# A four-layer graph network on one core: edge endpoints and weights picked by one-hot products in the message scatter, two tables read later, a constant row kept in PSUM

## The chip, the cores and the metric

The kernel runs on one core of one Trainium2 chip. The metric is the device time of one execution in microseconds (us); the kernel before takes 3303.75 us, the median of 3 runs (3297.28 to 3305.84). Five engines of the core work from queues of their own and wait for each other by semaphores: TensorE (PE), VectorE (DVE), ScalarE (ACT), GpSimd (POOL), which here issues every gather and scatter by a list of row numbers (indirect DMAs), and SyncE (SP), which issues the plain DMAs.

## What is computed

There are 100000 nodes of 128 features and 25000 edges (`src`, `dst`, a weight), sorted by `dst`. Four layers follow each other, each with a row normalisation and relu ahead of it:

```python
edge_index = jnp.stack([src, dst])
deg = jnp.maximum(jax.ops.segment_sum(jnp.ones(dst.shape, jnp.float32), dst, num_segments=100000), 1.0)
deg_isqrt = deg ** (-0.5)
h = jnp.maximum(_layernorm(x, axis=-1), 0.0)
x = x + _L0_gnn_ref(h, src, dst, L0_gnn_W, L0_gnn_b)      # [h, max over h[dst] per src] @ W.T + b
h = jnp.maximum(_layernorm(x, axis=-1), 0.0)
x = x + _L1_gnn_ref(h, edge_index, ...)   # edge features [h[src], h[dst]], two batch norms over the edges, sum per dst
h = jnp.maximum(_layernorm(x, axis=-1), 0.0)
x = x + _L2_gnn_ref(h, deg_isqrt[:, None], src, dst, L2_gnn_W1, L2_gnn_W2)   # messages per edge, sum per dst, + h @ W1, leaky, unit length
h = jnp.maximum(_layernorm(x, axis=-1), 0.0)
x = x + _L3_gnn_ref(h, src, dst, edge_weight, ...)        # x[src] * coef summed per dst, two products
return x
```

## The kernel before

**Tiles.** Nodes go in 196 blocks of 512 rows (`BLOCKS`), a tile of 128 partitions by 4 rows (`G`) of 128 features each; two blocks are a pair, 98 pairs (`PAIRS`). Edges go in 49 chunks of 512 (`CHUNKS`), also 128 by 4; an indirect DMA moves 128 rows, so a chunk takes 4 of them per table, 196 in all.

**Stages.** All engines but GpSimd meet at the end of each (`phase_end`). *index*: DVE sorts the edges by `src` and by `dst`, makes tables of positions, segment ends and counts, and SP writes lines of them to memory and reads them back shifted. Also, a table `payload` of 25000 rows of four numbers (`src`, `dst`, weight, nothing) is written to memory (L1354). *layer0*: first all nodes (`dense1_*`), while GpSimd gathers the 196 tiles of edge rows (L540) and writes the first 34 of 49 chunks of the map `row_of` (`map_ends`, L552: where the last row of a node's segment lies). Then the edges: DVE normalises the rows of a chunk and scans them for the maximum of a segment (L513), PE turns and multiplies (L612, L620), ACT copies the product into one of four slots `messages` (L602), DVE adds the counts (L584), and GpSimd adds the slot's rows to `state` (`scatter0_pool`, L632). A slot is written again when the scatter of four chunks earlier has landed. *layer1a*: the nodes' part of layers 2 and 3 for all 98 pairs (`dense2_*`), and woven into it, one chunk per two pairs, the first product of the edge layer (`layer1a_*`). *layer1b*, *layer1c*: the second product with its batch norm, and the sums over `dst`. *layer2* and *layer3*: the messages of the last two layers, per chunk.

**What sets the order.** Each engine's queue is written out by `run_steps(count, stages)`: in step n it emits each stage for item n − lag, in the order of the list. In layer1a a stage with three numbers, `(odd or even step, lag, stage)`, is emitted in every second step. Every queue runs in order, so an instruction behind a waiting one waits too, DMAs on SP and GpSimd included.

**GpSimd in layer1a** (`layer1a_pool`) does, per chunk: `fields`, four gathers of payload rows by the sorted order of `dst` (L810); `tables`, three small copies that spread them into `src_t`, `weight_t`, `dst_t` (L816 to L818); `gather_src` and `gather_dst`, four gathers each of `state` rows by these tables (L827, L837); and in the first 15 chunks `late_map`, the other 15 chunks of `map_ends` (L552). SP moves the gathered `dst` rows on to memory (`spill`, L804), which waits for the gather; node rows are loaded and results stored by the same queue (L649, L656, L662). After the last chunk GpSimd reads the map: `find_rows_pool`, 196 gathers of single numbers `src_row_t` (L561), which only layer2's gathers (`gather_of`, L1067) use. Layer2's gathers also wait for `ends2_stored`, the end of layer1c.

**The constant row.** What layer 3 gives for a node without edges is the same row for every node. It is made once in PSUM bank 7, copied to the SBUF tile `quiet` (L1575) and added to every block by `final_x` (L725); ACT's squares in layer1a write their unused output in turn to the tile `square` and to bank 7 (`scrap`, L757).

## Time and profile before

| | us |
|---|---|
| median of 3 runs (lowest, highest) | 3303.75 (3297.28, 3305.84) |
| the profiled execution | 3298.23 |
| its span in the profile | 3296.4 |
| busy: POOL / DVE / ACT / PE | 2377.8 / 2217.2 / 1773.6 / 1765.4 |
| stage index (0 to 308) | 308 |
| layer0, nodes (308 to 744) | 436 |
| layer0, message scatter (744 to 1110) | 366 |
| layer1a (1110 to about 2120) | about 1010 |
| layer1b and layer1c (about 2120 to 2310) | about 190 |
| wait for the map, then layer2 (2310 to 2780) | 470 |
| layer3 (2780 to the end) | 516 |

The profiled execution lies 1.8 us outside its span and 5.5 us under the median. The profile names each instruction by engine, line and tile. Busy time counts an engine's own work; an indirect DMA counts on POOL for the time in which GpSimd writes its descriptors. PEclk is TensorE's granted clock as a share of full speed (2.4 GHz); 0.5 is its lower level, 1.2 GHz. GpSimd is busiest over the span, but the stages have different limits, so each is read by itself.

### The profile page before, as it was taken

The page shows a single profiled execution, that of the slowest core. Times are in us where ns is not written, and L with a number is a line of the kernel's source. Part 1 is how long each engine was busy: PE and PEld are TensorE (multiplying, and loading weights), DVE is VectorE, ACT ScalarE, POOL GpSimd, SP SyncE. Part 2 cuts the span into 40 slices and gives each one's busy share as a digit, 9 for nine tenths or more (in the row PEclk, how much of TensorE's full clock was granted, in tenths as well). Part 3 has the DMA queues.
Part 4 walks back from the last instruction along what each step waited for, and adds up shares of the span by engine and source line. Part 5 has one row for each costly group of instructions (what it writes and reads, how often), then busy time and mean ns, then how long its engine had stood idle before and what let it go on. Part 6 is the DMA issues. An engine that isn't in the chain of part 4 may idle for free.

```text
span 3296.4 us, 39840 instructions
## 1 busy us (share of the span) xinstructions
PE 1765.4 (54%) x8759; PEld 1312.2 (40%) x8759; DVE 2217.2 (67%) x8157; ACT 1773.6 (54%) x5706; POOL 2377.8 (72%) x2314
## 2 busy tenths in 40 slices
PE   0101999994333255556666666664066663554453
PEld 0101766663333244444554544323055553332231
DVE  6631888884333378889999999768088886433332
ACT  0001999994333256667777777773077775322221
POOL 4776777778888777777777777777755553777777
PEclk9999999996555567777777777785578887655556
DMA  6334999975554376666666666338144453322222
GB/s 226 97 86 159 299 305 290 256 210 57 54 55 49 65 189 165 177 186 220 208 212 221 201 209 220 108 105 283 39 108 118 121 124 83 92 82 85 86 86 65
DMA packets 379389, 494.51 MB, mean 150 GB/s; under 512 B 72071, under 2 KB 200637, under 8 KB 379154
## 3 DMA queue, kind: packets, MB, share of 16 engines
q1 hardware_dynamic: 288210, 389.28, 37.7%
q0 software_dynamic: 90944, 102.70, 16.4%
q8 instruction: 74, 1.21, 0.2%
q14 instruction: 161, 1.32, 0.1%
HBM read 247.13 MB, written 246.22 MB: 150 GB/s over the span
## 4 chain that ended last, share of the span: by engine, by line
POOL 30%; DVE 20%; issue 17%; ACT 13%; DMA 10%; PE 6%; SPq 3%; ACTq 0%; DVEq 0%; POOLq 0%
ACT na_h L277 7%; POOL src_row_t L561 7%; POOL rows_ab L1067 7%; POOL out_x L1226 6%; POOL state L632 5%; DMA state<-rows_ab,end_t 4%; DVE nd_stat L238 4%; DVE xin L715 4%; DMA out_x<-feat_cd 3%; DVE ne_stat L238 3%; POOL feat_b L524 2%; POOL feat_cd L524 2%; DVE feat_cd L725 2%; ACT feat_a L452 2%; ACT feat_cd L452 1%
## 5 line engine op out<-in xcount | busy, mean ns | idle before, releaser
L1067 POOL DMA_INDIRECT rows_ab<-state,src_row_t x392 | 393.6, 1004 | 270.1 <-ACT na_h L277 119.5
L787 PE MATMUL bank<-m1w,feat_a 128*128 128x128 f32 x1568 | 292.1, 347 | 211.2 <-DVE feat_b L696 140.1
L787 PEld LDWEIGHTS bank<-m1w,feat_a 128*128 128x128 f32 x1568 | 277.1, 260 | 273.5 <-issue 242.3
L632 POOL DMA_INDIRECT state<-rows_ab,end_t x196 | 304.4, 1553 | 59.8 <-issue 47.9
L238 DVE BATCH_NORM_STATS2 ne_stat<-rows_ab 128x6 f32<-128x128 f32 x392 | 85.2, 280 | 370.3 <-DMA rows_ab<-state,src_row_t 369.8
L827 POOL DMA_INDIRECT rows_o<-state,src_t x196 | 207.0, 1056 | 100.2 <-issue 90.7
L837 POOL DMA_INDIRECT rows_o<-state,dst_t x196 | 231.1, 1179 | 59.7 <-issue 59.4
L561 POOL DMA_INDIRECT src_row_t<-row_of,src_t x196 | 219.4, 1119 | 65.0 <-issue 65.0
L261 ACT ACTIVATE ne_small<-ne_small,eps_col 128x4 f32<-128x4 f32 (+1 forms) x147 | 43.4, 295 | 388.9 <-DVE ne_small L256 388.9
L277 ACT ACTIVATE na_h<-xin,nd_small 128x128 f32<-128x128 f32 x528 | 249.3, 744 | 0.5 <-DVE nd_small L270 0.5
L810 POOL DMA_INDIRECT pay<-payload,idx_dst x196 | 202.1, 1031 | 61.5 <-issue 59.5
L552 POOL DMA_INDIRECT row_of<-end_rows,end_t x196 | 194.6, 993 | 64.4 <-issue 64.4
L540 POOL DMA_INDIRECT hidden<-e_rows,idx_src x196 | 195.3, 996 | 63.4 <-issue 59.5
L1226 POOL DMA_INDIRECT out_x<-rows_o,end_t x196 | 196.1, 1001 | 59.7 <-issue 59.1
L620 PE MATMUL bank<-wneigh,feat_b 128*128 128x128 f32 x392 | 99.0, 432 | 198.3 <-DVE feat_b L513 198.3
L926 PE MATMUL bank<-feat_ends,e1s 128*128 128x512 f32 x98 | 94.7, 1067 | 191.0 <-issue 179.2
L465 PE MATMUL bank<-ident,na_h 128*128 128x128 f32 (+1 forms) x784 | 129.2, 288 | 79.0 <-ACT na_h L277 73.1
L620 PEld LDWEIGHTS bank<-wneigh,feat_b 128*128 128x128 f32 x392 | 84.8, 319 | 217.4 <-DVE feat_b L513 217.4
L1287 PE MATMUL bank<-ident,na_h 128*128 128x128 f32 x196 | 52.5, 420 | 221.4 <-DVE na_h L1246 221.4
L778 PE MATMUL bank<-ident,na_h 128*128 128x128 f32 (+1 forms) x784 | 147.2, 322 | 39.3 <-DVE na_h L690 39.3
L725 DVE TENSOR_TENSOR feat_cd<-xin,quiet 128x512 f32<-128x512 f32 x196 | 126.4, 683 | 56.0 <-DMA out_x<-feat_cd 56.0
L1208 PE MATMUL bank<-m1w,feat_a 128*128 128x128 f32 x392 | 102.1, 351 | 113.6 <-DVE feat_b L1104 113.6
(226 smaller groups left out, 6602.8 us busy)
## 6 DMA issues: line engine op xcount, KB each, us to landing
state<-rows_o SPq DMA_DIRECT2D x244, 260.0 KB, 4.0
state<-xin SPq DMA_DIRECT2D x195, 256.0 KB
out_x<-feat_cd SPq DMA_DIRECT2D x195, 256.0 KB
rows_ab<-state SPq DMA_DIRECT2D x131, 260.0 KB, 4.5
xin<-in_x SPq DMA_DIRECT2D x131, 256.0 KB, 4.8
mask<-mask_line SPq DMA_DIRECT2D x196, 128.0 KB, 3.3
xin<-state SPq DMA_DIRECT2D x98, 256.0 KB, 2.7
xin<-state SPq DMA_DIRECT2D x64, 260.0 KB
```

Of the source, the lines that this page charges most:

```text
L238: last = v.bn_stats(self.stat[0:parts, t % 4, at * G + g, :], rows[0:parts, g, 0:P])
L277: last = nc.scalar.activation(out[0:parts, g, :], rows[0:parts, g, 0:P], ACT.Relu, bias=self.small[0:parts, t % 4, 6, col:col + 1], scale= ...
L540: pool.indirect_dma_start(out=slice_of(hidden, c * G + g, P), out_offset=None, in_=e_rows, in_offset=index_of(idx_t[0][:, :], c, g), bound ...
L552: pool.indirect_dma_start(out=row_of, out_offset=index_of(end_t[:, 1, :], c, g), in_=end_rows[:, c * G + g:c * G + g + 1], in_offset=None, ...
L561: pool.indirect_dma_start(out=src_row_t[:, c * G + g:c * G + g + 1], out_offset=None, in_=row_of, in_offset=index_of(src_t[:, :], c, g), b ...
L632: pool.indirect_dma_start(out=state, out_offset=index_of(end_t[:, 0, :], c, g), in_=messages[c % 4][:, g, :], in_offset=None, compute_op=A ...
L787: last = nc.tensor.matmul(banks[2 + b % 2][0:n, g * P:(g + 1) * P], feat_a[:, b % 2, g * P:g * P + n], W["m1w"][:, :], start=True, stop=True)
L810: pool.indirect_dma_start(out=pay[:, c % 4, g, :], out_offset=None, in_=payload, in_offset=index_of(idx_t[1][:, :], c, g), bounds_check=em ...
L827: pool.indirect_dma_start(out=ends_s[:, s, g, :], out_offset=None, in_=state[0:N, :], in_offset=index_of(src_t[:, :], c, g), bounds_check= ...
L837: pool.indirect_dma_start(out=ends_d[:, s, g, :], out_offset=None, in_=state[0:N, :], in_offset=index_of(dst_t[:, :], c, g), bounds_check= ...
L1067: pool.indirect_dma_start(out=rows_ab[:, s, g, 0:width], out_offset=None, in_=source, in_offset=index_of(src_row_t[:, :], c, g), bounds_ch ...
L1226: pool.indirect_dma_start(out=out, out_offset=index_of(end_t[:, 1, :], c, g), in_=rows_o[:, s, g, 0:P], in_offset=None, bounds_check=nmax, ...
```

## The change

Three parts, and what follows from them.

1. *Picking instead of payload gathers.* `payload`, `fields` and `tables` go. In the index stage the edge table is turned into an SBUF tile `edge_table`: 128 columns of the edge array's rows as partitions, two halves k, each with 98 values of `src` and 98 weights. For each edge in `dst` order its original position is split into a column (0 to 255, written to memory as `column_line`) and a row (`row_t`). In the message scatter of layer0, per chunk: SP loads the columns of 512 edges into all 128 partitions; ACT makes two one-hot tiles from them (`square_off`: (column − p)², then `one_hot`: relu(1 − that)); PE multiplies each 128 edges by both halves of the table (8 matmuls of 196 columns); DVE picks from each product the value at the edge's row by a compare, a multiply and a sum (8 `scalar_tensor_tensor` with `accum_out`), which gives `src_f` and `weight_t`. `dst_t` comes straight from the sorted keys. After the last chunk DVE makes `src_t` of `src_f`.
2. *The map is read beside the row gathers.* In layer1a GpSimd's third group of a chunk is now `map_step`: the first 15 chunks write the map as before, the other 34 read it (`find_rows`). The last 15 chunks of the read stand behind layer1a.
3. *The constant row in PSUM.* After the scatter DVE copies `quiet` back to bank 7; `final_x` adds bank 7, and the squares' unused output goes to `quiet`.

The diff, cut to its core:

```diff
@@ index stage, SyncE
-            sp.wait_ge(pack_ready, 1)
-            sp.dma_start(payload[0:FULL * 2 * P, :].rearrange("(r f) w -> r (f w)", f=2 * P),
-                         pack[0:FULL, :, :].rearrange("p f w -> p (f w)")).then_inc(pack_out, 16)
...
+            sp.wait_ge(columns_ready, 1)
+            sp.dma_start(column_line[0, :].rearrange(line_view, h=2, q=P),
+                         sort_spare[:, 1, :].rearrange("q (h p) -> q h p", h=2)).then_inc(columns_out, 16)
@@ index stage, VectorE
-            v.tensor_copy(pack[:, :, 0], keys[:, 0, :])
-            v.tensor_copy(pack[:, :, 1], keys[:, 1, :])
-            v.tensor_copy(pack[:, :, 2], weights_in[:, :]).then_inc(pack_ready, 1)
...
             v.wait_ge(key_ready, 1)
+            link(v.tensor_scalar(tmp_i[:, 0, :], result[:, 1, :].bitcast(I32), 2 * P - 1, None, ALU.bitwise_and))
+            v.tensor_copy(sort_spare[:, 1, :], tmp_i[:, 0, :]).then_inc(columns_ready, 1)
...
+            link(v.drain())
+            v.drain().then_inc(table_ready, 1)
             v.wait_ge(neighbours_in, 64)
...
+            v.wait_ge(fields_turned, 1)
+            v.tensor_copy(dst_t[:, :], banks[3][:, 0:TILES])
+            v.tensor_copy(edge_table, banks[4][:, 0:4 * EROWS].rearrange("p (k w) -> p k w", k=2)).then_inc(fields_taken, 1)
             v.wait_ge(before_in, 64)
@@ message scatter of layer0
             for s in range(4):
                 sp.wait_ge(dense_out[s], 16 * len(range(s, BLOCKS, 4)))
             sp.sem_inc(state_stored, 1)
-            for c in range(4, CHUNKS):
-                masks(c)
+            for c in range(CHUNKS):
+                columns_in(sp, c)
+                if c >= 4:
+                    masks(c)
...
+        def columns_in(sp, c):
+            if c >= 4:
+                wait(sp, pick_squared, c - 3)
+            sp.dma_start(columns[c % 4], column_line[0:1, c * ROW:(c + 1) * ROW].to_broadcast([P, ROW])
+                         ).then_inc(e_kept[c % 4], 16)
...
+            def square_off(c):
+                a.wait_ge(e_kept[c % 4], columns_landed(c))
+                if c >= 2:
+                    wait(a, pick_mm, c - 1)
+                for k in range(2):
+                    last = nc.scalar.activation(hot[c % 2][k], columns[c % 4], ACT.Square, bias=pick_cols[:, k:k + 1])
+                last.then_inc(pick_squared.sem, 1)
+            def one_hot(c):
+                wait(a, pick_squared, c + 1)
+                for k in range(2):
+                    last = nc.scalar.activation(hot[c % 2][k], hot[c % 2][k], ACT.Relu, bias=pick_cols[:, 2:3], scale=-1.0)
+                last.then_inc(pick_ready.sem, 1)
...
+            def rows(c):
+                wait(p, pick_ready, c + 1)
+                if c == 0:
+                    wait(p, d1_ready, BLOCKS)
+                if c >= 2:
+                    wait(p, picked, c - 1)
+                for g in range(G):
+                    for k in range(2):
+                        last = nc.tensor.matmul(pick_bank(c, g), hot[c % 2][k][:, g * P:(g + 1) * P], edge_table[:, k, :],
+                                                start=(k == 0), stop=(k == 1))
+                last.then_inc(pick_mm.sem, 1)
...
+            def choose(c):
+                wait(v, pick_mm, c + 1)
+                if c >= 1:
+                    wait(v, picked, c)
+                for g in range(G):
+                    at = c * G + g
+                    for f, table in enumerate((src_f, weight_t)):
+                        last = v.scalar_tensor_tensor(picked_out[:, g, f, :], row_numbers, row_t[:, at:at + 1],
+                                                      pick_bank(c, g)[:, f * EROWS:(f + 1) * EROWS], ALU.is_equal, ALU.mult,
+                                                      accum_out=table[:, at:at + 1])
+                last.then_inc(picked.sem, 1)
...
-                               (1, lambda c: ne.shift(v, c)), (3, counts)])
+                               (1, lambda c: ne.shift(v, c)), (3, counts)] + pick_vector(v))
+            wait(v, picked, CHUNKS)
+            v.tensor_copy(src_t[:, :], src_f[:, :]).then_inc(fields_done, 1)
+            v.tensor_copy(banks[7][:, :], quiet[:, :]).then_inc(quiet_done, 1)
+            v.wait_ge(quiet_done, 2)
...
-            run_steps(CHUNKS, [(0, lambda c: ne.root(a, c)), (1, relu), (3, copy)])
+            run_steps(CHUNKS, [(0, lambda c: ne.root(a, c)), (1, relu), (3, copy)] + pick_scalar(a))
...
-            run_steps(CHUNKS, [(3, product), (2, turn)])
+            run_steps(CHUNKS, [(3, product), (2, turn)] + pick_tensor(p))
@@ layer1a
-        scrap = [square, rows4(banks[7][:, :])]
+        scrap = [square, rows4(quiet[:, :])]
...
-                v.tensor_tensor(final[0:n, b % 2, :], x3_slots[b % 4][0:n], quiet[0:n, :], ALU.add).then_inc(d2_ready.sem, 1)
+                v.tensor_tensor(final[0:n, b % 2, :], x3_slots[b % 4][0:n], banks[7][0:n, :], ALU.add).then_inc(d2_ready.sem, 1)
...
-            def late_map(c):
-                if EARLY_MAP + c < CHUNKS:
+            def map_step(c):
+                if c < LATE_MAP:
                     map_ends(pool, nmax, EARLY_MAP + c)
-            return [(0, 0, fields), (0, 1, tables), (0, 1, gather_src), (1, 1, gather_dst), (1, 1, late_map)]
+                else:
+                    find_rows(pool, nmax, c - LATE_MAP)
+            return [(0, 0, gather_src), (1, 0, gather_dst), (1, 0, map_step)]
@@ GpSimd's queue
             scatter0_pool(pool, rmax)
-            dense2_pool(pool, layer1a_pool(pool, nmax, emax))
-            find_rows_pool(pool, nmax)
+            pool.wait_ge(fields_done, 1)
+            dense2_pool(pool, layer1a_pool(pool, nmax))
+            for c in range(CHUNKS - LATE_MAP, CHUNKS):
+                find_rows(pool, nmax, c)
             layer2_pool(pool, rmax)
```

GpSimd's queue in layer1a, two of the first 15 chunks, before (`pay` is the payload row's tile, `rows_o` takes the gathered node rows):

```order
L810 DMA pay<-payload,idx_dst 128x4 x4
L816 CAST src_t<-pay 128x4
L817 COPY weight_t<-pay 128x4
L818 CAST dst_t<-pay 128x4
L827 DMA rows_o<-state,src_t 128x130 x4
L837 DMA rows_o<-state,dst_t 128x130 x4
L552 DMA row_of<-end_rows,end_t 100000x1 x4
```

And now, where the 15th chunk's group of the map's writes is followed by the first of its reads:

```order
L893 DMA rows_o<-state,src_t 128x130 x4
L903 DMA rows_o<-state,dst_t 128x130 x4
L627 DMA row_of<-end_rows,end_t 100000x1 x4
L893 DMA rows_o<-state,src_t 128x130 x4
L903 DMA rows_o<-state,dst_t 128x130 x4
L636 DMA src_row_t<-row_of,src_t 128x1 x4
```

A chunk is 12 indirect DMAs in every case; before it was 16 and three copies in the first 15 chunks, 12 and three copies in the others.

ScalarE's queue in the message scatter, two chunks, before:

```order
L261 ACTIVATE ne_small<-ne_small,eps_col 128x4
L277 ACTIVATE nb_h<-hidden,ne_small 128x128 x4
L602 ACTIVATE rows_ab<-bank 128x4x128
L261 ACTIVATE ne_small<-ne_small,eps_col 128x4
L277 ACTIVATE nb_h<-hidden,ne_small 128x128 x4
L602 ACTIVATE rows_ab<-bank 128x4x128
```

And now (L586 makes the one-hot tiles of the chunk before, L580 squares the next columns):

```order
L266 ACTIVATE ne_small<-ne_small,eps_col 128x4
L282 ACTIVATE nb_h<-hidden,ne_small 128x128 x4
L681 ACTIVATE rows_ab<-bank 128x4x128
L586 ACTIVATE xin<-xin,pick_cols 128x512 x2
L580 ACTIVATE xin<-xin,pick_cols 128x512 x2
```

The one-hot pair stands behind the copy of the message, which itself waits for PE's product of the same step.

TensorE's queue in the message scatter before (L620 is the message product, L612 the transposes):

```order
L620 MATMUL bank<-wneigh,feat_b 128x128 x4
L612 MATMUL bank<-ident,nb_h 128x128 x4
L620 MATMUL bank<-wneigh,feat_b 128x128 x4
L612 MATMUL bank<-ident,nb_h 128x128 x4
L620 MATMUL bank<-wneigh,feat_b 128x128 x4
```

And now (L699 and L691 are these two, L600 the products with the edge table):

```order
L699 MATMUL bank<-wneigh,feat_b 128x128 x4
L691 MATMUL bank<-ident,nb_h 128x128 x4
L600 MATMUL bank<-rows_ab,xin 128x196 x8
L699 MATMUL bank<-wneigh,feat_b 128x128 x4
L691 MATMUL bank<-ident,nb_h 128x128 x4
```

The eight products of a chunk now stand ahead of the next message product.

## Rows read from the trace of the kernel before

**Rows 1.** The page, chain of waits: shares of the span by line.

```profile
ACT na_h L277 7%; POOL src_row_t L561 7%; POOL rows_ab L1067 7%; POOL out_x L1226 6%; POOL state L632 5%; DMA state<-rows_ab,end_t 4%; DVE nd_stat L238 4%; DVE xin L715 4%; DMA out_x<-feat_cd 3%; DVE ne_stat L238 3%; POOL feat_b L524 2%; POOL feat_cd L524 2%; DVE feat_cd L725 2%; ACT feat_a L452 2%; ACT feat_cd L452 1%
```

**Rows 2.** Stretches from:to, length; busy us (instructions) by engine; granted clock, DMA share, GB/s.

```profile
400.00:500.00 100.00, 98.13 (x615) 69.80 (x615) 85.89 (x379) 100.00 (x262) 76.64 (x77) 1.00 0.94 303
744.00:1110.00 366.00, 135.74 (x572) 117.08 (x572) 127.45 (x540) 113.09 (x277) 304.53 (x197) 0.56 0.50 52
1112.37:1475.00 362.63, 195.58 (x923) 160.09 (x924) 291.66 (x1125) 218.29 (x852) 284.76 (x306) 0.71 0.62 165
1475.00:2085.00 610.00, 385.73 (x1951) 303.17 (x1949) 604.52 (x2322) 461.02 (x1807) 450.59 (x488) 0.78 0.67 213
2371.00:2780.00 409.00, 244.55 (x1568) 224.06 (x1568) 332.53 (x1274) 296.96 (x1127) 198.15 (x200) 0.80 0.44 108
```

**Rows 3.** DVE's waits from 1106 to 1475: total us, times, longest.

```profile
DVE feat_cd L725 <- DMA out_x<-feat_cd: 53.8, 16, 6.5
DVE ne_stat L238 <- DMA rows_o<-state,dst_t: 8.0, 2, 4.3
```

**Rows 4.** Timeline, POOL: start, duration, work [idle before]; then the page's group L561.

```profile
1142.96 1.02 POOL L827 DMA_INDIRECT rows_o<-state,src_t  x1 [0.27 <-POOL dst_t L818]
...
1164.76 1.02 POOL L827 DMA_INDIRECT rows_o<-state,src_t  x1 [0.27 <-POOL dst_t L818]
...
L561 POOL DMA_INDIRECT src_row_t<-row_of,src_t x196 | 219.4, 1119 | 65.0 <-issue 65.0
```

**Rows 5.** Timeline around the end of layer1c, SP and POOL.

```profile
2310.30 0.64 SPq L1050 DMA_DIRECT2D xin<-state  x1
...
2369.32 1.00 POOL L561 DMA_INDIRECT src_row_t<-row_of,src_t  x1 [0.30 <-issue]
2371.91 0.99 POOL L1067 DMA_INDIRECT rows_ab<-state,src_row_t  x1 [1.60 <-DMA src_row_t<-row_of,src_t]
```

**Rows 6.** Start of the message scatter: timeline, and two of the page's DMA issues.

```profile
733.44 30.56 SPq L493 DMA_DIRECT2D mask<-mask_line  x11
...
742.43 0.60 ACT L602 ACTIVATE rows_ab<-bank 128x512 f32<-128x512 f32 x1 [0.24 <-PE bank L620]
...
743.83 1.59 POOL L632 DMA_INDIRECT state<-rows_ab,end_t  x1 [0.35 <-issue]
...
state<-rows_o SPq DMA_DIRECT2D x244, 260.0 KB, 4.0
...
mask<-mask_line SPq DMA_DIRECT2D x196, 128.0 KB, 3.3
```

**Rows 7.** Groups by line, 744 to 1110: count, busy, mean ns, idle before.

```profile
L584 DVE COPY rows_ab<-count_t 128x4 f32<-128x4 f32 x48 | 8.7, 182 | 200.7 <-DMA state<-rows_ab,end_t 200.7
```

**Rows 8.** Timeline, PE: matmuls of 128 and of 512 columns, two records each.

```profile
744.62 2.08 PE L620 MATMUL bank<-wneigh,feat_b 128*128 128x128 f32 x8 [1.37 <-DVE feat_b L513]
...
757.52 1.16 PE L620 MATMUL bank<-wneigh,feat_b 128*128 128x128 f32 x8 [1.37 <-DVE feat_b L513]
...
1699.04 2.04 PE L926 MATMUL bank<-feat_ends,e1s 128*128 128x512 f32 x2 [3.74 <-issue]
1700.87 1.92 PE L927 MATMUL bank<-feat_ends,e1d 128*128 128x512 f32 x2
```

**Rows 9.** ACT and DVE operations like the new ones: one line's durations, then timeline.

```profile
L1009 ACT ACTIVATE feat_a<-hidden,bn_shift,bn_scale x49: 798/814/817, 2192.8 to 2299.8; 128x512 f32<-128x512 f32 x49
...
2080.36 2.17 DVE L715 SCALAR_TENSOR_TENSOR xin<-feat_b,len_small,rows_ab 128x128 f32<-128x128 f32 x8
...
2070.43 0.19 ACT L757 ACTIVATION_READ_ACCUMULATOR bank<-feat_b 128x1 f32 x1
```

**Rows 10.** Adds of 128x512 in layer1a: the page's group L725, a timeline row of L696.

```profile
L725 DVE TENSOR_TENSOR feat_cd<-xin,quiet 128x512 f32<-128x512 f32 x196 | 126.4, 683 | 56.0 <-DMA out_x<-feat_cd 56.0
...
2076.29 0.68 DVE L696 TENSOR_TENSOR feat_b<-feat_b,bank 128x512 f32<-128x512 f32 x1
```

**Rows 11.** Timeline, DVE in the index stage.

```profile
211.87 0.69 DVE L1524 TENSOR_TENSOR mask_b<-hidden 128x512 bf16<-128x512 f32 x1 [30.27 <-DMA hidden<-key_line]
```

107 lines of the change are left out of this document (64 added, 43 removed).

## The prediction, made before the changed kernel ran

> **What bounds the kernel now.** I read the chain of waits first, then the stretches, then the waits and the timeline of the stages that the change touches. The chain [rows 1] has GpSimd's `src_row_t` reads (L561) with 7% of the span and the scatter (L632 with its DMA) with 9%, so GpSimd sets the end in pieces, not everywhere. The reader is to see in [rows 2] that the stages differ. In the message scatter (744 to 1110) POOL is busy 304.5 of 366 us and every other engine under 40%. In layer1a there are two regimes: up to 1475 DVE is busy 291.7 of 362.6 us, after it 604.5 of 610, that is 99.1%. So the late part is bound by DVE, and the early part by something else. [Rows 3] say what: DVE waits 53.8 us for the stores of `out_x`, in 16 waits. The stores are not slow; SP's queue is in order, and its `spill` waits for the gathered `dst` rows, with node loads and stores behind it. Who is late is GpSimd: its chunks start 21.8 us apart (1142.96 to 1164.76, [rows 4]), which is 16 indirect DMAs at 1.30 us each (1.00 of work and 0.30 of issue, as in [rows 5]), 20.8 us, and three copies. Last, [rows 5]: SP starts layer2's loads at 2310.30, when layer1c has ended, but GpSimd is still reading the map until 2369.32 and starts layer2's gathers at 2371.91.
>
> **Payload gathers out of layer1a.** GpSimd's chunk falls from 16 DMAs and three copies to 12 DMAs, 12 x 1.30 = 15.6 us. The work that DVE has in a chunk is more: scaling the 22 us of an early chunk by DVE's share gives 22 x 291.7 / 362.6 / 0.991 = 17.9 us or more [rows 2]. So DVE becomes the bound from the first chunk on: the early 362.6 us become 291.7 / 0.991 = 294.3, a gain of 68. I leave 2 us for the first chunks, whose node loads still stand behind the first spill. **−66 us.** Bounds: only the waits for stores go (−54), or all idle time (−71). The reads of the map that take the payload gathers' place in the late chunks have the same price (1.30), and nobody in layer1a waits for them; GpSimd is busy 450.6 of 610 us there and keeps 2 us or more of slack per chunk. The first read waits for all map writes, which were issued a whole chunk earlier.
>
> **The map's reads.** Of 196 reads 136 go under layer1a. The other 60 (78 us) start when layer1a's gathers end, near 2090, and end near 2170, long before layer1c at 2310. So what is late next is layer1c itself, and the gain is not 136 x 1.30 = 177 us but only 2371.9 − 2310.3 = 61.6 [rows 5]. SP loaded layer2's first rows and masks under this wait; that cover is gone, and they now share the DMA engines with the first gathers. I charge 2 us (0 to 6). **−60 us.**
>
> **The start of the scatter.** Now the first scatter goes at 743.83, about 10 us after SP has stored the last block and issued the first mask (733.44) [rows 6]. The new `columns_in(0)` stands in SP's queue behind the wait for these stores: landing 4.0 us, then the load of 256 KB, for which the mask's 3.3 us for 128 KB is the nearest row, and 4.0 the one of its size. So the columns are there at about 741.5. ACT's `square_off(0)` waits for them, and its `relu(0)`, `relu(1)` behind it. From there the first message takes: two squares (1.6), relu and one-hot of step 1 (1.6 + 1.6), PE's eight products (5.6 at the lower clock, below) twice before the first message product, since `rows` of steps 1 and 2 stand ahead of it, the product 2.1 and the copy 0.8: 741.5 + 1.6 + 3.3 + 5.6 + 1.1 + 5.6 + 2.1 + 0.8 = about 761.5. **+17 us**, from +10 (upper clock) to +22. GpSimd has nothing else to do there: the whole map part ahead of it ends just before 743.8 already.
>
> **The pace of the scatter.** GpSimd takes 7.43 us a chunk (four scatters of 1.55 and 0.30), and DVE waited 200.7 us for a free slot [rows 7]: production is ahead and has up to four slots of slack. The new work per chunk: *ACT*, four passes over 128x512 from SBUF at 0.81 [rows 9] = 3.2, with 113.1 / 49 = 2.3 now: 5.5 us. *DVE*, eight picks over 98 elements. The nearest row is L715, 2.17 / 8 = 0.27 for 128 elements from SBUF: 2.2 us; if each has a second instruction that reads the accumulator, as ACT has (0.19, [rows 9]), 3.7. With 127.5 / 49 = 2.6 now that is 4.8 to 6.3 us, and about 1 us of gaps between linked small ones. *PE*: a product of 512 columns takes 1.83 us at the lower clock (start to start, 1699.04 to 1700.87, [rows 8]), one of 128 takes 2.08 / 4 = 0.52; 196 columns between them, 0.70: eight are 5.6 us, and 2.8 to 3.5 at the upper clock (half; or 1.16 / 4 x 196 / 128); I take 3.0. With 135.7 / 49 = 2.8 now PE comes to 8.4 us at the lower clock, above 7.43, and 4.6 at the upper.
>
> No engine sums above 7.43 except PE at the lower clock, but the queues make a loop through two: message product, ACT's copy behind it, the one-hot pair behind the copy, PE's eight products behind that, and the next message product behind them. Lower clock: 2.08 + 0.24 + 0.60 + 1.63 + 0.24 + 5.6 = 10.4 us. Upper: 1.16 + 2.71 + 3.0 = 6.9. So the pace hangs on how long the upper clock is granted. Rows for that [rows 2]: PE busy 37% of the time, clock 0.56; 60% in layer2, 0.80; 63% in layer1a, 0.78; 98% in the nodes' part of layer0, 1.00. The new scatter keeps PE busy 8.4 of 10.4 us (81%) at the lower level and about 64% at the upper. Between 0.80 and 1.00 I take 0.86, that is 72% of the time at the upper level: 1 / (0.72 / 6.9 + 0.28 / 10.4) = 7.6 us per chunk. **+8 us** for 49 chunks; at 0.80 it would be 8.0 us and +28, at 1.00 nothing.
>
> The Trainium skill (VectorE: DVE Perf Modes, section "Two Vector instructions with no wait between them") says that an operation that also writes out its accumulator is two instructions; by it the upper value of DVE's sum holds, 6.3 and not 4.8 us, still under GpSimd's 7.43. The skill also speaks against this change (TensorE: Matmul & The Clock Gate, section "Why this matters for your kernels"): idle gaps between bursts of matmuls send the clock back to half. Each chunk has such a gap, copy plus one-hot less the transposes, about 1.5 us. By that rule the slow rival below would be likely; layer2's 0.80 with PE idle 40% of the time speaks against it.
>
> **Edits at nothing.** The index stage: DVE's 13 new small operations stand ahead of a wait of 30.3 us [rows 11], and the two copies out of PSUM ahead of a wait for the memory line; SP loses two payload stores and gains one of 128 KB. If the cover were gone it would be some 5 us; I take 0, from −4 to +3. The constant row: L725 adds two SBUF operands in 683 ns, L696 one from SBUF and one from PSUM in 0.68 [rows 10], so 196 times nothing; 0.05 us either way would be ±10 us in a stage that DVE bounds. The last copies of layer0's DVE (`src_t`, bank 7) lie under the last scatter.
>
> **Sum.** −66 − 60 + 17 + 8 = −101 us against the profiled execution's own 3298.2 (span 3296.4 and 1.8 around it): 3197. That execution lies 5.5 under the median of the three, so 3303.75 − 101 = **3203 us**.
>
> **Rivals.** *A, half the clock most of the time.* If the granted clock stays at 0.70, the pace is 1 / (0.4 / 6.9 + 0.6 / 10.4) = 8.6 us: +59 in place of +8, 3254 us. For it: the gaps in every chunk. Against: PE's busy share is above that of every stage that gets 0.78 or more. *B, slower.* The clock stays at the lower level throughout, as in 88% of the scatter now: 10.4 us per chunk, +145, so −66 − 60 + 17 + 145 = +36, 3340 us. It decides from 9.65 us per chunk on, where 49 x 2.22 eats the 109 us that are left. Against it: 81% busy at the lower level with a clock that stays down is in no row. *C, cheaper start.* The columns land early, the clock is still up from the nodes' part, and all idle time of layer1a goes: −71 − 62 + 10 = −123, 3181 us. *D, layer1a does not reach DVE's bound.* Spills stay late because gathers of 12 DMAs land late; half of the gain stays out: +33, 3236 us. Against: after 1475 it is GpSimd with 12 DMAs and three copies, and DVE is at 99%.
>
> **Chances.** My forecast, 3185 to 3225 us, 0.60; C and lower 0.10; D 0.06; A and up to 3290, 0.17; within 0.3% of before 0.03; B and all that is slower 0.04. A measurement of this kernel can tell about 0.3% (10 us) from no change. Faster 0.93, same 0.03, slower 0.04. The range 3178 to 3262 leaves out the lower end of C, the upper end of A, and B.
>
> **What the new profile would show.** Right: DVE at 99% from the start of layer1a, waits for `out_x` under 10 us in all; chunks of gathers near 18 to 19 us apart from the first; layer2's first gather within 2 us of SP's first layer2 load; no `src_row_t` in the chain; scatters 7.4 to 7.6 us per chunk, clock above 0.8, first scatter 17 us after the end of the map's writes. Wrong: POOL waiting for `rows_ab` in the scatter stage, with PE's L600 in the chain (A or B); or DVE's picks far above 0.3 us each, which would make DVE the scatter's bound at more than 7.43 us; or layer1b and layer1c themselves longer.

## The result and the profile after

The changed kernel takes **3164.34 us** (median of 4 runs, 3159.79 to 3167.86), beside 3303.25 us for the kernel before (4 runs): ratio 0.9583, 95% interval 0.9568 to 0.9597, a gain of 139 us. The forecast was 3203 us with a range of 3178 to 3262: the sign and the two large gains came as said, but the time fell 14 us under the low end of the range. The profiled execution has a span of 3163.6 us, 132.8 less than that of before. The differences below are between these two spans.

The chain of waits of the changed kernel, by line. To be compared with [rows 1], with care: the profile follows this chain back only to 2052 us, the end of layer1a, while that of before reaches back to the index stage. What it shows is that GpSimd's reads of the map (7% before) are gone from the part behind 2052. It says nothing of the scatter, which lies ahead of that.

```profile
POOL rows_ab L1135 7%; POOL out_x L1294 6%; DMA mask<-mask_line 2%; PE bank L1276 1%; DVE ne_stat L243 1%; PE bank L1277 1%; PE bank L1278 1%; ACT feat_a L1030 1%; ACT square L1242 1%; ACT hidden L1035 1%; DVE rows_o L1201 1%; ACT feat_cd L1234 1%; DVE feat_cd L1177 1%; DVE feat_b L1172 0%; DVE feat_cd L1182 0%
```

Stretches of the changed kernel: from:to, length, busy us (instructions) of PE, PEld, DVE, ACT and POOL, granted clock, DMA share, GB/s. They answer to [rows 2].

```profile
744.00:1110.00 366.00, 226.47 (x1324) 214.23 (x1324) 219.58 (x1294) 225.10 (x461) 304.59 (x197) 0.88 0.60 83
1112.37:1475.00 362.63, 219.07 (x1156) 174.87 (x1156) 354.06 (x1376) 267.88 (x1055) 247.53 (x238) 0.80 0.72 208
1475.00:2040.00 565.00, 344.38 (x1769) 270.35 (x1770) 558.23 (x2148) 428.91 (x1686) 380.45 (x366) 0.80 0.65 209
2240.00:2649.00 409.00, 243.50 (x1568) 222.86 (x1568) 332.55 (x1274) 296.95 (x1127) 198.53 (x201) 0.81 0.46 114
```

The first line is the message scatter: GpSimd is as busy as before (304.6 of 366 us), PE, DVE and ACT have 91 to 112 us more each, and the pace of its 196 scatters is the same (table below). The second is the early part of layer1a: DVE is busy 97.6% of it, 80.4% before; in the third it is 98.8%.

DVE's waits from 1106 to 1475 (total us, times, longest), which answer to [rows 3]: 16 waits for stores of `out_x`, 53.8 us, have become one of 3.8.

```profile
DVE nd_stat L243 <- DMA rows_ab<-state: 34.0, 2, 31.5
DVE feat_cd L804 <- DMA out_x<-feat_cd: 3.8, 1, 3.8
```

The wait of 34.0 us is layer1a's start; it was 36.0 before. The timeline of GpSimd there, the first gather of three chunks in a row (start, duration, work, idle time before and its releaser), answers to [rows 4]: the chunks are 18.4 and 17.4 us apart, 21.8 before, and GpSimd now waits for ACT, whose own waits there are for PE and DVE; DVE is the one that is busy throughout.

```profile
1141.61 1.04 POOL L893 DMA_INDIRECT rows_o<-state,src_t  x1 [0.30 <-issue]
...
1160.00 1.04 POOL L893 DMA_INDIRECT rows_o<-state,src_t  x1 [2.83 <-ACT nb_h L282]
...
1177.42 1.04 POOL L893 DMA_INDIRECT rows_o<-state,src_t  x1 [1.97 <-ACT nb_h L282]
```

The end of layer1c, against [rows 5]: SP's first layer2 load and GpSimd's first layer2 gather are 0.6 us apart, and it is GpSimd that waits, since the reads ended with the one at 2095.5. Before they were 61.6 us apart.

```profile
2238.57 0.64 SPq L1118 DMA_DIRECT2D xin<-state  x1
2239.20 0.99 POOL L1135 DMA_INDIRECT rows_ab<-state,src_row_t  x1 [142.73 <-SPq L1071]
```

The largest miss is early, in the index stage. In the timelines, GpSimd gets its first free slot of edge rows at 72.35 in place of 87.17; SP's first masks go at 719.76 in place of 733.44 [rows 6]. Before, the two payload stores (L1354, L1357) stand directly ahead of the first edge rows in SP's queue. First the rows of before:

```profile
67.63 0.25 SPq L1354 DMA_DIRECT2D payload<-hidden  x1
67.92 1.26 SPq L1357 DMA_DIRECT2D payload<-hidden  x1
69.23 7.74 SPq L532 DMA_DIRECT2D e_rows<-feat_b  x4
...
87.17 0.94 POOL L524 DMA_INDIRECT feat_b<-in_x,dst_e_t  x1 [27.04 <-DMA e_rows<-feat_b]
```

And two of after:

```profile
72.35 1.14 POOL L533 DMA_INDIRECT feat_b<-in_x,dst_e_t  x1 [12.87 <-DMA e_rows<-feat_b]
...
719.76 1.76 SPq L502 DMA_DIRECT2D mask<-mask_line  x4
```

Term by term, as each stage moved (from the starts of the same work in both traces):

| term | forecast | measured | from |
|---|---|---|---|
| index stage, up to SP's first masks | 0 (−4 to +3) | −13.7 | 733.44, 719.76 |
| start of the scatter, from there to the first scatter | +17 | +13.3 | 10.39 before, 23.70 after |
| pace of the scatter, first to last of 196 | +8 | 0.0 | 362.2 in both |
| layer1a | −66 | −69.7 | 1007.3 before, 937.6 after |
| layer1b and layer1c | 0 | −1.5 | 75.8 and 117.5, now 75.2 and 116.6 |
| wait for the map and its lost cover | −60 | −61.1 | 61.6, 0.6; layers 2 and 3 924.5, 924.4 |

The first term holds the nodes' part of layer0 too, which only moved: its first product starts at 316.42 before and at 302.77 now. The sum is −132.7, against −101.

### The profile page after: what moved, and what is told of

The parts are those of the page before. It is cut to its first block and busy times, and to the rows that moved or that the text cites. A ratio compares the mean times of both kernels' runs of the same rounds, so it can differ in the third digit from the quotient of the medians.

```text
span 3163.6 us, 42259 instructions
## 1 busy us (share of the span) xinstructions
PE 1831.1 (58%) x9549; PEld 1387.9 (44%) x9549; DVE 2308.6 (73%) x8951; ACT 1891.0 (60%) x5902; POOL 2094.2 (66%) x1971
## 3 DMA queue, kind: packets, MB, share of 16 engines
q0 software_dynamic: 84672, 102.29, 16.5%
q14 instruction: 168, 1.38, 0.2%
## 5 line engine op out<-in xcount | busy, mean ns | idle before, releaser
L866 PE MATMUL bank<-m1w,feat_a 128*128 128x128 f32 x1568 | 279.8, 337 | 158.7 <-DVE feat_b L775 103.7
L866 PEld LDWEIGHTS bank<-m1w,feat_a 128*128 128x128 f32 x1568 | 265.5, 250 | 224.0 <-issue 147.7
L903 POOL DMA_INDIRECT rows_o<-state,dst_t x196 | 204.2, 1042 | 59.7 <-issue 53.3
L600 PE MATMUL bank<-rows_ab,xin 128*128 128x196 f32 x784 | 170.1, 379 | 116.4 <-ACT xin L586 116.4
L549 POOL DMA_INDIRECT hidden<-e_rows,idx_t x196 | 195.3, 997 | 63.4 <-issue 59.5
L1294 POOL DMA_INDIRECT out_x<-rows_o,end_t x196 | 195.8, 999 | 59.7 <-issue 59.1
L600 PEld LDWEIGHTS bank<-rows_ab,xin 128*128 128x128 f32 x784 | 154.4, 221 | 127.8 <-ACT xin L586 127.8
L474 PE MATMUL bank<-ident,na_h 128*128 128x128 f32 (+1 forms) x784 | 129.1, 288 | 79.0 <-ACT na_h L282 73.1
L1276 PE MATMUL bank<-m1w,feat_a 128*128 128x128 f32 x392 | 101.3, 349 | 113.0 <-DVE feat_b L1172 113.0
L243 DVE BATCH_NORM_STATS2 nd_stat<-xin 128x6 f32<-128x128 f32 x784 | 160.4, 277 | 1.0 <-DMA xin<-in_x 1.0
L282 ACT ACTIVATE na_h<-rows_ab,ne_small 128x128 f32<-128x128 f32 x392 | 160.9, 488 | 0.2
L243 DVE BATCH_NORM_STATS2 nd_stat<-rows_ab 128x6 f32<-128x128 f32 x656 | 134.1, 277 | 34.0 <-DMA rows_ab<-state 34.0
```

Of the source, the lines that this page charges most:

```text
L243: last = v.bn_stats(self.stat[0:parts, t % 4, at * G + g, :], rows[0:parts, g, 0:P])
L282: last = nc.scalar.activation(out[0:parts, g, :], rows[0:parts, g, 0:P], ACT.Relu, bias=self.small[0:parts, t % 4, 6, col:col + 1], scale= ...
L549: pool.indirect_dma_start(out=slice_of(hidden, c * G + g, P), out_offset=None, in_=e_rows, in_offset=index_of(idx_t[:, :], c, g), bounds_c ...
L600: last = nc.tensor.matmul(pick_bank(c, g), hot[c % 2][k][:, g * P:(g + 1) * P], edge_table[:, k, :], start=(k == 0), stop=(k == 1))
L866: last = nc.tensor.matmul(banks[2 + b % 2][0:n, g * P:(g + 1) * P], feat_a[:, b % 2, g * P:g * P + n], W["m1w"][:, :], start=True, stop=True)
L903: pool.indirect_dma_start(out=ends_d[:, s, g, :], out_offset=None, in_=state[0:N, :], in_offset=index_of(dst_t[:, :], c, g), bounds_check= ...
```

## The experiments

The runs stood in three groups, each on one chip with the kernel before beside it; its medians there were 3301.77, 3306.60 and 3300.28 us. Chips differ by some us, so across groups the ratios are compared.

**1 to 3. What made the index stage shorter.** The changed kernel with the payload stores back in their place in SP's queue, filled from a spare tile, and read by nobody:

```diff
+            spare_row = rows_o[:, :, :, :].rearrange("p i g d -> p (i g d)")
+            sp.dma_start(payload[0:FULL * 2 * P, :].rearrange("(r f) w -> r (f w)", f=2 * P),
+                         spare_row[0:FULL, 0:8 * P]).then_inc(pack_out, 16)
+            sp.dma_start(payload[FULL * 2 * P:E, :].rearrange("(r f) w -> r (f w)", r=1),
+                         spare_row[FULL:FULL + 1, 0:4 * LEFT]).then_inc(pack_out, 16)
             edge_rows_sync(sp, 0, EARLY_ROWS)
```

The first run has both stores, the second only the tail (one partition, 2.6 KB), the third only the large one (97 partitions of 4096 bytes, 388 KB).

> The changed kernel with two stores to a table that nobody reads put back where the payload stores were, ahead of the first stores of edge rows in SyncE's queue: 97 partitions of 4096 bytes, and one partition of 2688 bytes. Theory S (the 13.7 us that the index stage lost came from these stores): GpSimd waits about 27 us for its first free slot of edge rows instead of 12.9, the nodes' part starts near 309 us, and the whole takes 3164 + 14 = 3178 us. Rival R (they came from the VectorE copies and memsets that went, or from another order of the transfers): 3164 to 3166 us, wait still 12.9.

> As e1 but with only the small store, one partition of 2688 bytes. Theory S1 (this store is what holds up the queue behind it: its issue took 1.26 us, and memory traffic fell to 24 GB/s in the 4 us behind it): the wait is 25 us or more and the whole about 3177 us. Rival S2 (the 388 KB of the large store are in the way): the wait stays under 15 us and the whole at 3164 to 3166.

> As e1 but with only the large store, 97 partitions of 4096 bytes. Theory S1: 388 KB at the 370 GB/s of that stretch are 1 us, so the wait is near 14 us and the whole 3165 us. Rival S2: the wait is 25 us or more and the whole 3177 us.

Measured: both 3179.49 us (ratio 0.9639, 0.9601 to 0.9677), the tail alone 3163.33, the large one alone 3178.72 (0.9637, 0.9599 to 0.9674). The large one alone is 15.4 us slower than the tail alone on the same chip, and SP's first masks go at 733.45 with it and at 719.46 with the tail (733.44 before the change, 719.76 after). So the stores are the cause of the whole term, and of the two it is the large one. GpSimd's wait for its first slot in the list of waits, with the tail alone:

```profile
POOL feat_b L535 <- DMA e_rows<-feat_b: 13.0, 1, 13.0
```

With the large store alone:

```profile
POOL feat_b L535 <- DMA e_rows<-feat_b: 27.5, 1, 27.5
```

Why one store of 388 KB delays the next by 14 us, the view of the DMA engines shows: GB/s in 40 slices of 0.6 us from 66 to 90. Of the kernel before:

```profile
GB/s 381 361 163 38 24 24 24 24 27 14 20 27 61 389 41 338 126 341 116 317 147 294 167 246 382 246 51 27 27 232 232 27 20 25 27 24 41 24 126 27
```

And of the changed kernel:

```profile
GB/s 385 381 160 52 246 386 379 382 389 369 386 386 376 232 133 109 41 0 109 0 109 0 89 304 161 103 0 109 0 109 0 109 338 154 55 61 48 0 102 7
```

Before, the rate falls to 24 GB/s again and again until about 90 us, and one engine of 16 at the full rate seen here would give 385 / 16 = 24. At that rate the 397 thousand bytes of the store (388 KB) would take 16.5 us, an estimate from these two rates. That looks like a store that all goes over one DMA engine, with SP's next stores waiting for their share on it. Fewer bytes of another shape should then be harmless.

**4. The same store with 96 partitions** in place of 97, 4096 bytes each:

```diff
-            sp.dma_start(payload[0:FULL * 2 * P, :].rearrange("(r f) w -> r (f w)", f=2 * P),
-                         spare_row[0:FULL, 0:8 * P]).then_inc(pack_out, 16)
+            sp.dma_start(payload[0:(FULL - 1) * 2 * P, :].rearrange("(r f) w -> r (f w)", f=2 * P),
+                         spare_row[0:FULL - 1, 0:8 * P]).then_inc(pack_out, 16)
```

> The large payload store put back, but of 96 partitions of 4096 bytes instead of 97. In the profile with 97 partitions the DMA engines moved only 22 to 27 GB/s for some 16 us behind it, a sixteenth of the 370 to 390 just before, and 397 KB at 24 GB/s are 16.5 us. Theory (97 rows cannot be shared out evenly, so all of the store goes over one of the 16 DMA engines): 96 rows go over 16 engines, 1 us, GpSimd's wait for its first free slot stays near 13 us, no stretch at 24 GB/s: 3162 to 3167 us. Rival (a store with rows of 4096 bytes, or to this place, is slow by its form): the wait is 27 us again and the time 3177 to 3182 us.

Measured: 3168.45 us (ratio 0.9607, 0.9588 to 0.9627), 3 us above the changed kernel's 3165.38 in the same group and within the reach of both intervals. The list of waits of this run:

```profile
POOL feat_b L535 <- DMA e_rows<-feat_b: 13.5, 1, 13.5
```

And its DMA view, 66 to 90 again:

```profile
GB/s 385 381 312 66 185 267 280 335 399 379 389 393 393 382 386 324 202 140 34 89 0 109 0 130 372 147 7 109 0 109 0 109 253 184 109 55 55 0 109 0
```

One partition less, 1% fewer bytes, and the stretches at 24 GB/s are gone, and with them 14.0 of the 14.6 us of wait. The number of partitions is the cause. That 97 rows go to a single engine is worked out from the rate; no row shows the engines one by one, and only 97 and 96 were tried, so which other numbers are slow is not shown.

**5. The start of the scatter: picks three steps later.** Squares, one-hot pair, products and picks keep their order but lag behind the messages, so that the first message needs no column:

```diff
-            return [(1, one_hot), (0, square_off)]
+            return [(1 + PICK_LAG, one_hot), (PICK_LAG, square_off)]
...
-            return [(1, rows)]
+            return [(1 + PICK_LAG, rows)]
...
-            return [(2, choose)]
+            return [(2 + PICK_LAG, choose)]
```

> The changed kernel with all four steps of the picking three steps later in each queue, so that the first messages do not stand behind the columns' load and the first one-hot tiles. If the picking costs the scatter only its late start (12.6 us of GpSimd's idle time), the first scatter goes 1 us or less after the last write of the map and the whole takes 3164 - 12 = 3152 us. Rival: the last three chunks' picks stick out behind the last scatter, or the pace of 7.43 us per chunk is lost since four slots of lead are no longer built up: 3160 us or more.

Measured: **3149.17 us** (3148.10 to 3152.89; ratio 0.9549, 0.9511 to 0.9586), 15 us under the changed kernel and 14.2 under the run with the tail store alone, which stood on the same chip. GpSimd in the timeline of this run:

```profile
728.54 0.98 POOL L629 DMA_INDIRECT row_of<-end_rows,end_t  x1 [0.31 <-issue]
729.83 1.59 POOL L713 DMA_INDIRECT state<-rows_ab,end_t  x1 [0.30 <-issue]
```

The first scatter follows the last map write without a gap. The last scatter is at 1092.0, 362.2 us after it, so all of the start comes back at the end, and the picks that now come three chunks after the last message cost nothing that shows: the first gather of layer1a is 3.6 us behind the last scatter, 3.5 in the changed kernel.

**6. The eight products computed twice**, which leaves the picked values as they are:

```diff
-                for g in range(G):
+                for g in [g for g in range(G) for _ in range(2)]:
                     for k in range(2):
```

> The changed kernel with each of the 8 products with the edge table computed twice. By the loop through the queues (message product, copy, one-hot pair, products), the upper clock gives 1.1 + 2.7 + 5.7 = 9.5 us per chunk, above GpSimd's 7.43: 49 x 2.1 = about 100 us more, 3265 us, and GpSimd waits for ScalarE's messages. Rival (TensorE is far from the bound, its busy 4.6 + 2.6 = 7.2 us fit in 7.43): 3164 to 3170 us.

Measured: 3216.71 us (ratio 0.9731, 0.9715 to 0.9747), 49 us by the ratios in place of 100, and not nothing. The timeline of PE in the changed kernel, the products of two successive chunks:

```profile
957.22 2.92 PE L600 MATMUL bank<-rows_ab,xin 128*128 128x196 f32 x16 [1.47 <-ACT xin L586]
...
962.94 2.75 PE L600 MATMUL bank<-rows_ab,xin 128*128 128x196 f32 x15 [1.47 <-ACT xin L586]
```

And with the products doubled:

```profile
957.62 5.57 PE L600 MATMUL bank<-rows_ab,xin 128*128 128x196 f32 x32 [1.47 <-ACT xin L586]
...
963.03 1.05 PE L699 MATMUL bank<-wneigh,feat_b 128*128 128x128 f32 x8
...
964.12 0.60 ACT L681 ACTIVATE rows_ab<-bank 128x512 f32<-128x512 f32 x1 [2.42 <-PE bank L699]
964.61 1.32 ACT L586 ACTIVATE xin<-xin,pick_cols 128x512 f32<-128x512 f32 x2
...
965.99 1.76 PE L600 MATMUL bank<-rows_ab,xin 128*128 128x196 f32 x9 [1.47 <-ACT xin L586]
```

The loop through PE and ACT is real: doubled products make a chunk 8.37 us (957.62 to 965.99), above GpSimd's 7.43, and 49 × 0.94 is 46 us; the first and last scatter are 405.9 us apart instead of 362.2. But the loop is 5.72 us long in the changed kernel, not 6.9. From the start of the products to the start of the message product it is 5.41 us here (2.76 in the changed kernel), and the rest of the loop is 2.96: ACT's copy starts 1.09 us after the message product starts, the one-hot pair 0.49 after that, the next products 1.38 after that. The working had put the pieces end to end, 1.40 + 0.60 + 1.87, with each one's whole duration.

A stretch in the middle of this run:

```profile
848.00:948.00 100.00, 82.82 (x528) 79.97 (x528) 55.94 (x335) 58.17 (x121) 74.51 (x48) 1.00 0.52 80
```

PE is at work 83% of the time with a gap of 1.47 us in every chunk, and the granted clock is 1.00. ACT's copy never waits for a free slot here, only for PE: it is production that bounds.

**7. The reads of the map.** First all 196 behind layer1a, with the payload gathers gone:

```diff
                 if c < LATE_MAP:
                     map_ends(pool, nmax, EARLY_MAP + c)
-                else:
-                    find_rows(pool, nmax, c - LATE_MAP)
...
-            for c in range(CHUNKS - LATE_MAP, CHUNKS):
+            for c in range(CHUNKS):
                 find_rows(pool, nmax, c)
```

> The changed kernel with all 196 reads of the map behind layer1a again, as before; the payload gathers stay away. Layer1a is bound by VectorE in both, so it ends at the same time, and GpSimd's 196 x 1.30 = 255 us start near 2015 and end near 2272; layer2's first gather goes at about 2274 instead of 2239: 3164 + 35 = 3199 us. Rival (layer1b and layer1c are slowed or layer1a is sped up by the reads' place): more than 10 us away from that.

Measured: 3228.99 us (ratio 0.9768, 0.9751 to 0.9784), 65 us above the changed kernel (61 by the ratios) and 30 above what was expected. The reads start at 2011.2, and the end is here:

```profile
2293.12 1.00 POOL L636 DMA_INDIRECT src_row_t<-row_of,src_t  x1 [0.30 <-issue]
2296.27 0.99 POOL L1133 DMA_INDIRECT rows_ab<-state,src_row_t  x1 [2.16 <-DMA src_row_t<-row_of,src_t]
```

Layer2 starts 57.1 us later than in the changed kernel (2239.20), and layers 2 and 3 take 930.3 us instead of 924.4. At 1.30 us a read, the price within layer1a, 196 are 255 us; 282 have passed. Stretches of this run, of the reads alone (from:to, length, GpSimd's busy us with the number, clock, DMA share, GB/s):

```profile
2087.00:2117.00 30.00, 22.93 (x23) 1.00 0.02 1
2117.00:2200.00 83.00, 62.51 (x48) 0.52 0.84 270
```

In layer1b, with the DMA engines 2% busy, a read costs 30 / 23 = 1.30 us; in layer1c, with them 84% busy, 83 / 48 = 1.73. At 1.30 throughout the reads would have ended near 2266 and layer2 started some 29 us late instead of 57.1. So about half of the returned wait is the place of the reads, as expected, and the other half is their higher price beside layer1c's traffic.

Then the second part of the change alone: the kernel before, payload gathers kept, with 34 chunks of reads woven into layer1a.

```diff
                 if EARLY_MAP + c < CHUNKS:
                     map_ends(pool, nmax, EARLY_MAP + c)
+                else:
+                    find_rows(pool, nmax, c - (CHUNKS - EARLY_MAP))
...
-            find_rows_pool(pool, nmax)
+            for c in range(EARLY_MAP, CHUNKS):
+                find_rows(pool, nmax, c)
```

> The kernel before with part 2 of the change alone: payload gathers and their copies stay, the map is read beside the row gathers from the 16th chunk on. Then GpSimd has 16 indirect DMAs and three copies in every chunk, 22 us, where VectorE needs 18.8: 34 chunks x 3.3 = 112 us more in layer1a, and the 61 us of waiting for the map behind layer1c go: 3303 + 51 = 3354 us, slower. Rival (part 2 is worth its 61 us by itself, GpSimd having slack): 3242 us.

Measured: 3355.79 us, slower than before by about 50 us (ratio 1.0156, 1.0138 to 1.0174), as expected. The waits of DVE from 1475 to 2240 in this run:

```profile
DVE feat_cd L725 <- DMA out_x<-feat_cd: 111.1, 37, 5.6
```

And the first gather of two chunks, GpSimd's timeline:

```profile
1636.93 1.02 POOL L827 DMA_INDIRECT rows_o<-state,src_t  x1 [0.27 <-POOL dst_t L818]
...
1659.34 1.18 POOL L827 DMA_INDIRECT rows_o<-state,src_t  x1 [0.27 <-POOL dst_t L818]
```

All chunks are now 22.4 us apart, and the stores of `out_x` hold DVE up to the end. The wait of 62 us at the map is gone here too, but layer2's first gather starts at 2425.8, 53.9 us later than before. With these 62 us gone, layer1a has grown by some 115 us; 112 were expected. The two parts belong together: the first empties the four places per chunk which the second fills.

**8. The constant row back in SBUF**, five rounds:

```diff
-            v.tensor_copy(banks[7][:, :], quiet[:, :]).then_inc(quiet_done, 1)
-            v.wait_ge(quiet_done, 2)
...
-        scrap = [square, rows4(quiet[:, :])]
+        scrap = [square, rows4(banks[7][:, :])]
...
-                v.tensor_tensor(final[0:n, b % 2, :], x3_slots[b % 4][0:n], banks[7][0:n, :], ALU.add).then_inc(d2_ready.sem, 1)
+                v.tensor_tensor(final[0:n, b % 2, :], x3_slots[b % 4][0:n], quiet[0:n, :], ALU.add).then_inc(d2_ready.sem, 1)
```

> The changed kernel with part 3 undone: the last add reads the constant row from SBUF, and the squares' unused output goes to PSUM bank 7 again. The adds took 683 ns before and 679 after, so the theory is no change: 3164 us within 3. Rival (VectorE bounds layer1a, and each of 196 adds is 0.03 to 0.05 us shorter from PSUM): 3170 to 3175 us.

It gave 3173.10 us (ratio 0.9598), 9 us above the changed kernel (5 by the ratios), which would make this part worth 5 to 9 us. But the add takes the same time (min, median and max in ns, then first and last start). From SBUF, in this run:

```profile
L802 DVE TENSOR_TENSOR feat_cd<-xin,quiet x196: 672/681/693, 1133.2 to 2042.9; 128x512 f32<-128x512 f32 x195, 40x512 f32<-40x512 f32 x1
```

From PSUM, in the changed kernel:

```profile
L804 DVE TENSOR_TENSOR feat_cd<-xin,bank x196: 669/679/689, 1134.7 to 2040.5; 128x512 f32<-128x512 f32 x195, 40x512 f32<-40x512 f32 x1
```

From the first gather of layer1a to layer2's first one it was 1131.2 us against 1130.0, and 7.6 us of the difference lay in layers 2 and 3, whose code is the same: there GpSimd's 196 scatters into `out_x` (L1292) took 1031 ns each, against 999 in the changed kernel (L1294), 6.4 us in all. So both kernels ran again on one chip.

> The changed kernel as it is, beside the next run on one chip: a yardstick. If the 9 us of the constant row in SBUF were only the chip (the run of it stood on a chip where the kernel before took 3306.6 us and not 3303.25, and 7.6 of the 9 us lay in layers 2 and 3, whose code is the same), this kernel reads near the next one, within 3 us. If the constant row in PSUM is really worth something, it stays 6 to 9 us below the next one.

> The constant row in SBUF again, paired with the changed kernel on the same chip. Theory of no value (an add of 128x512 took 680 ns from SBUF and 680 ns from PSUM in the two profiles): 0 to 3 us above the changed kernel. Rival (the squares' unused output in bank 7 or the read of SBUF costs other engines something): 6 to 9 us above it.

Measured: 3165.38 us for the changed kernel (ratio 0.9592, 0.9576 to 0.9609) and 3169.26 for the row in SBUF (0.9607, 0.9591 to 0.9624). 3.9 us is between the two expectations, and the intervals overlap. In these traces too the stretch from layer1a's first gather to layer2's first is within 1 us (1128.7 and 1129.5). So most of the 9 us was not the constant row; whether 0 or 4 us are real stays open, and they are not in layer1a.

The second kernel's six executions show how much one execution can move by itself: five were between 3167.22 and 3171.53, the profiled one 3150.12. Layer2 in its profile:

```profile
2239.00:2650.00 411.00, 223.19 (x1572) 205.12 (x1572) 337.33 (x1309) 300.92 (x1138) 214.58 (x214) 0.85 0.47 117
```

And in that of the changed kernel beside it:

```profile
2238.00:2650.00 412.00, 246.41 (x1568) 225.39 (x1568) 332.41 (x1274) 296.92 (x1127) 201.22 (x202) 0.80 0.46 115
```

With a granted clock of 0.85 in place of 0.80, PE needs 23 us less for its work there, and GpSimd is 12 gathers further on at 2650. From layer2's first gather to the end it was 909.4 us against 925.8. Why the clock was higher in this one execution stays open.

**9. A version that goes on from there.** With the first wait known, the rest of it (12.9 us) is open to the same means: SP has 49 stores of spare tables ahead of the first edge rows. The late picks, with SP's queue in another order:

```diff
-        EARLY_ROWS = 30
+        EARLY_ROWS = 32
...
-            with sp.Fori(0, CHUNKS) as c:
+            SPARES_FIRST, ROWS_FIRST = 24, 8
+            with sp.Fori(0, SPARES_FIRST) as c:
+                sp.dma_start(spare[bass.ds(c, 1)].rearrange("o p f -> (o p) f"), zero_rows[:, :]).then_inc(spare_out, 16)
+            edge_rows_sync(sp, 0, ROWS_FIRST)
+            with sp.Fori(SPARES_FIRST, CHUNKS) as c:
                 sp.dma_start(spare[bass.ds(c, 1)].rearrange("o p f -> (o p) f"), zero_rows[:, :]).then_inc(spare_out, 16)
...
-            edge_rows_sync(sp, 0, EARLY_ROWS)
+            edge_rows_sync(sp, ROWS_FIRST, EARLY_ROWS)
```

> The version with the picks three steps later, and in the index stage SyncE stores 24 of the 49 spare tables, then the first eight chunks of edge rows, then the other 25 spare tables; 32 chunks of edge rows instead of 30 stand ahead of the sorted keys. Theory (GpSimd's two waits for free slots, 12.9 and 7.2 us, stand on the path that sets the end of the index stage): the first goes, and of the second some 5 us may stay, since SyncE's queue is then held by the keys at an earlier point of GpSimd's row: 12 to 15 us below the late picks, near 3136 us. Rival (the sort on VectorE and the lines behind it end the index stage next): 3143 to 3149 us.

Measured: **3140.71 us** (3137.66 to 3141.94; ratio 0.9520, 0.9503 to 0.9537), 24.7 us under the changed kernel in the same group, 8 to 10 under the late picks (as they stand and by the ratios) and the fastest version here. GpSimd has one wait for edge rows left in the index stage, where the late picks had 12.9 and 5.2:

```profile
POOL feat_b L533 <- DMA e_rows<-feat_b: 4.3, 1, 4.3
```

The first scatter starts at 718.8, 11.0 us before that of the late picks; for the whole kernel 12 to 15 us were expected.

## Why the prediction was right or wrong

**What bounds the kernel: right.** Each stage moved as its own limit said. Layer1a went to DVE's bound from the first chunks, GpSimd's chunks came to 17.4 to 18.4 us, SP's spills no longer held the stores, and layer1a became 3.7 us shorter than the working allowed: −69.7, between the value taken (−66) and the bound for all idle time (−71). The 2 us kept back for the first chunks were not needed. DVE's share up to 1475 is 97.6% and not quite the 99% said.

**The map's reads: right**, −61.1 for −60. What was late next was layer1c, as the working said; the 2 us charged for the lost cover did not come. The runs under 7 show the same from both sides: reads left behind bring the wait back, and reads beside the gathers make the kernel some 50 us slower if the payload gathers stay. One price was too low: a read costs 1.30 us only while the DMA engines are nearly idle. In layer1a of the changed kernel, with them 66% busy, it is 1.40 us (1092 ns and 304 of issue), which GpSimd's slack covers; in the run with the reads behind it is 1.73 in layer1c.

**The step that failed: "Edits at nothing", the index stage, "I take 0, from −4 to +3".** It was −13.7. The working weighed DVE's 13 small operations, counted SP's stores (two lost, one gained), and gave the two lost ones no worth. What it did not ask is what stands behind a store: GpSimd's wait of 27.0 us for its first slot was in the trace of before, with the payload stores directly ahead of the edge rows that it waited for, and the DMA rate of 24 GB/s during that wait. Runs 1 to 4 settle it: with the large store back, 15.4 us more than with the tail alone; with the tail back, nothing; with one partition less, nothing again but 3 us within the noise. And the term reaches the end of the kernel whole: the first product of the nodes' part comes 13.7 us earlier and the first masks too.

**The pace of the scatter: the right mechanism, mis-sized**, +8 forecast, 0.0 measured. The forecast clock (0.86) was near the granted one (0.88), but that is partly luck, since it was read between the busy shares of other stages. The loop through PE and ACT is 5.72 us at the upper clock and not 6.9, since operations of one chain start before the one ahead has ended in the records, and the working added whole durations. With 5.72 for 7.43, production runs ahead until it has to wait for a free slot (ACT waits 43.5 us in all for scatters to land), and GpSimd's queue never runs dry. The working also averaged the two clock levels over all chunks; in fact the slow chunks come behind such waits (the slow rivals, below), and GpSimd waits for ACT no more than 0.3 us after the start. One of its sums is off by a little: 4.6 of 6.9 us is 67% and not 64%, which changes nothing. Run 6 confirms that the loop is what would bound, at 8.37 us.

**The start of the scatter: mis-sized**, +13.3 for +17, the order of events as said. The timeline of the changed kernel from SP's column loads on:

```profile
722.59 4.97 SPq L563 DMA_DIRECT2D xin<-column_line  x5
725.89 1.33 ACT L580 ACTIVATE xin<-xin,pick_cols 128x512 f32<-128x512 f32 x2 [4.72 <-DMA xin<-column_line]
...
730.22 5.55 PE L600 MATMUL bank<-rows_ab,xin 128*128 128x196 f32 x16 [11.56 <-ACT xin L586]
...
736.05 2.82 PE L600 MATMUL bank<-rows_ab,xin 128*128 128x196 f32 x16
...
740.31 1.16 PE L699 MATMUL bank<-wneigh,feat_b 128*128 128x128 f32 x8 [1.44 <-DVE feat_b L522]
...
743.46 1.59 POOL L711 DMA_INDIRECT state<-rows_ab,end_t  x1 [12.60 <-ACT rows_ab L681]
```

The columns were there 6.1 us after the first masks, not 8.1; the first eight products took 5.55 us, as worked out for the lower clock, and the second eight 2.82, since the clock had risen. Run 5 shows that the term is real: with the picks three steps later it goes entirely.

**The constant row: as forecast within what can be told.** Nothing in layer1a (the add is 679 ns from PSUM and 682 before), and 0 to 4 us open elsewhere.

**The slow rivals.** A and B needed a clock that stays low because each chunk has a gap. The gap that the working meant, copy and one-hot pair, is 1.47 us long, and it does no harm: in run 6 it stands in every chunk with a granted clock of 1.00. But the changed kernel has longer gaps too, where the copy waits for a slot, and the clock falls behind most of them. Three successive chunks of its timeline:

```profile
806.82 2.92 PE L600 MATMUL bank<-rows_ab,xin 128*128 128x196 f32 x16 [1.47 <-ACT xin L586]
814.85 5.60 PE L600 MATMUL bank<-rows_ab,xin 128*128 128x196 f32 x16 [3.71 <-ACT xin L586]
823.54 2.92 PE L600 MATMUL bank<-rows_ab,xin 128*128 128x196 f32 x16 [1.47 <-ACT xin L586]
```

Behind every gap of 1.47 us from 744 on, the eight products took 2.92 us. Of the 14 gaps of 2.99 to 5.55 us, 12 were followed by products of 4.47 to 5.60 us; at the lower level they took 5.55 at the start of the stage. So the stage has a granted clock of 0.88 and not 1.00. The Trainium skill says that an idle gap between bursts of matmuls, once it is long enough, sends the clock back to half (TensorE: Matmul & The Clock Gate, section "Why this matters for your kernels"); the trace agrees for these longer gaps, 3.71 us above, and not for those of 1.47 us, to which the prediction applied the rule. D did not come. C, which was given 0.10 with what lies below it, is nearest with 3181 us: layer1a (−71, measured −69.7), the wait (−62, −61.1) and a pace that costs nothing are as it had them. Its start (+10, +13.3) was not, since the clock was not up for the first products (5.55 us), and it has nothing of the index stage.

The groups by line of the scatter stage in the changed kernel, 744 to 1092 (count, busy us, mean ns, idle time before it and its releasers), show how the new work lies under GpSimd's:

```profile
L711 POOL DMA_INDIRECT state<-rows_ab,end_t x188 | 292.0, 1553 | 69.6 <-issue 50.9 <-ACT rows_ab L681 12.9 <-DVE rows_ab L659 5.8
...
L614 DVE SCALAR_TENSOR_TENSOR rows_ab<-rows_ab,row_t,bank 128x98 f32<-128x98 f32 x376 | 93.1, 313 | 22.1 <-PE bank L600 22.1
...
L614 DVE DVE_READ_ACCUMULATOR rows_ab<-rows_ab,row_t,bank 128x1 f32 x376 | 31.0, 82 | 0.1
```

GpSimd waits for ACT's copy 12.9 us in all, 12.6 of it the start. Each pick is two instructions, 313 and 82 ns. The Trainium skill says the same of operations that also write out their accumulator (VectorE: DVE Perf Modes, section "Two Vector instructions with no wait between them"), and the trace agrees. But the records overlap, and DVE is busy 219.6 / 49 = 4.5 us per chunk, under both values of the working (4.8 and 6.3).

**The sum.** Forecast −101, measured −132.7. Of the 31.7 us between them 13.7 are the index stage, 8 the pace, 3.7 the start, 3.7 layer1a and 2.6 the rest. All went the same way. The times themselves differ by 38 us (3203 and 3164); the other 7 are how the profiled executions lie to their medians, 5.5 below in the forecast's base and 1.0 above in the result, and no step of the working concerns them. The range had room for 25 us below the forecast: without the 13.7 of the index stage the time would have been 3178.0, just at its low end, so the other small terms had used up all the room.

## What to carry to other kernels

Before a plain DMA is costed at nothing, look at what stands behind it in its queue and at the DMA rate while it lands, not at its issue time; a stretch at a sixteenth of the full rate is a reason to reshape the transfer in front of it (here 96 partitions for 97) or to move it. Work added to queues that run beside the bounding engine costs something in pace only if its loop, read from start to start, is longer than that engine's time; beside that it costs the delay of the first item, and here lagging the new work by three steps removed this delay with no loss that shows. Two changes to one queue are tried together: here the second alone made the kernel about 50 us slower, and with the first it took 61 us of waiting away. A chain of waits is read only for the stretch that it covers.

## What was not expected of the hardware

- Behind a store of 97 partitions of 4096 bytes the DMA engines together moved about 24 GB/s in many slices, and GpSimd waited 14.6 us longer for the stores behind it; with 96 partitions they moved up to 399 GB/s and the wait was 0.6 us longer.
- Gaps of 1.47 us between PE's bursts left the clock up (1.00 in run 6); in the changed kernel, gaps of 2.99 to 5.55 us were followed by slower products (4.47 to 5.60 us in place of 2.92) in 12 of 14 cases.
- GpSimd's indirect reads of single numbers cost 1.30 us each with the DMA engines 2% busy, 1.40 with them 66% busy and 1.73 with them 84% busy.
- A chain of PE and ACT steps is shorter than the sum of its records: 5.72 us in place of 6.9, since the next step's record starts inside the last one's.
- The same code in layers 2 and 3 took 909.4 to 932.0 us in the profiled executions of these kernels. The 909.4 came with a granted clock of 0.85 in layer2 in place of 0.80; the 932.0 did not come from the clock (0.81 there) but with scatters into `out_x` of 1031 ns in place of 999. So a difference under 10 us between two medians from two chips shows nothing by itself.
